# A decoder layer with experts: order of weights, rows and tables at the entry to the expert slots

**Profiler page.** One profiled execution on the slowest core, in us unless ns is written; L12 is line 12 of the kernel. 1 busy time (PEld: TensorE's weight loads), 2 busy tenths in 40 slices (PEclk: granted clock), 3 DMA queues, 4 the chain that ended last, 5 costly groups with the idle time before them and its releaser, 6 DMA issues.

```text
span 686.5 us, 15332 instructions
## 1 busy us (share of the span) xinstructions
PE 605.1 (88%) x4551; PEld 510.8 (74%) x4552; DVE 451.4 (66%) x945; ACT 386.3 (56%) x866; POOL 292.3 (43%) x278
## 2 busy tenths in 40 slices
PE   3999999999999999999687744589999999999981
PEld 2777788877787778887565424489999999999970
DVE  4766989999899999899987542324444453535330
ACT  4657777887778887778878912323333242424210
POOL 1222213332146322365751352546565674747431
PEclk9999999999999999999998765889999999999995
DMA  8700011011111131111331143447474765653522
GB/s 323 260 2 2 32 63 63 32 63 47 47 63 44 51 112 48 62 54 41 97 128 56 33 159 70 116 106 201 85 206 76 206 149 138 150 136 68 91 47 31
DMA packets 26767, 64.50 MB, mean 94 GB/s; under 512 B 5328, under 2 KB 5328, under 8 KB 24656
## 3 DMA queue, kind: packets, MB, share of 16 engines
q1 hardware_dynamic: 17328, 44.19, 18.7%
q0 software_dynamic: 9392, 19.70, 15.2%
HBM read 45.24 MB, written 18.78 MB: 93 GB/s over the span
## 4 chain that ended last, share of the span: by engine, by line
PE 78%; issue 7%; DMA 4%; ACT 4%; DVE 3%; POOL 1%; SPq 0%; POOLq 0%; ACTq 0%; DVEq 0%
PE qk_ps L521 11%; PE qk_ps L523 10%; PE qk_ps L522 10%; PE t L527 6%; PE att L608 4%; PE vp L521 4%; PE vp L523 4%; PE vp L522 4%; PE att L521 3%; PE att L522 3%; PE att L523 3%; PE att L613 3%; PE att L600 3%; PE qk_ps L527 2%; PE att L619 2%
## 5 line engine op out<-in xcount | busy, mean ns | idle before, releaser
L521 PE MATMUL qk_ps<-wbig,xnT_hi 128*128 (+1 forms) x400 | 147.6, 369 | 18.4 <-issue 11.9
L522 PE MATMUL qk_ps<-wbig,xnT_hi 128*128 (+1 forms) x400 | 140.6, 352 | 0.0
L523 PE MATMUL qk_ps<-wbig,xnT_lo 128*128 (+1 forms) x400 | 140.5, 351 | 0.0
L521 PEld LDWEIGHTS qk_ps<-wbig,xnT_hi 128*128 128x128 f32 x400 | 77.3, 193 | 26.3 <-issue 22.1
L523 PEld LDWEIGHTS qk_ps<-wbig,xnT_lo 128*128 128x128 f32 x400 | 77.2, 193 | 5.8
L522 PEld LDWEIGHTS qk_ps<-wbig,xnT_hi 128*128 128x128 f32 x400 | 77.5, 194 | 4.0
L259 POOL TENSOR_TENSOR yT<-num,rden 128x512 f32<-128x512 f32 x16 | 21.4, 1338 | 131.3 <-issue 112.2
L886 ACT ACTIVATE scratch<-att,nb 128x128 f32<-128x128 f32 x256 | 73.6, 393 | 2.7 <-DVE nb L1270 2.7
L1088 ACT ACTIVATE kA<-qk_ps 128x352 f32<-128x352 f32 x34 | 15.8, 464 | 100.1 <-PE qk_ps L523 100.1
L1588 DVE TENSOR_TENSOR qT<-qk_ps,kA 128x352 f32<-128x352 f32 x34 | 17.8, 525 | 81.0 <-ACT kA L1088 81.0
L348 POOL TENSOR_TENSOR holdp<-holdp 128x1 f32<-128x1 f32 x68 | 13.3, 196 | 104.1 <-PE t L527 79.6
(11 more groups left out here) (200 smaller groups left out, 1520.9 us busy)
## 6 DMA issues: line engine op xcount, KB each, us to landing
wraw<-w_moe SPq DMA_DIRECT2D x16, 1088.0 KB, 5.2
vT<-ctxT SPq DMA_DIRECT2D x16, 256.0 KB, 2.7
ctx_rows<-ctx SPq DMA_DIRECT2D x16, 256.0 KB, 3.0
y_out<-xres SPq DMA_DIRECT2D x16, 256.0 KB, 2.1
x3n_rows<-x3n SPq DMA_DIRECT2D x16, 256.0 KB, 2.0
xres<-x SPq DMA_DIRECT2D x2, 1536.0 KB, 13.9
scratch<-w_qkv SPq DMA_DIRECT2D x4, 512.0 KB, 7.7
scratch<-w_qkv SPq DMA_DIRECT2D x1, 1024.0 KB, 11.0
```

The lines of the kernel that those rows point to most:

```text
L521: pe.matmul(dst, hi[:, k, :], w_hi, start=first, stop=False)
L522: pe.matmul(dst, hi[:, k, :], w_lo, start=False, stop=False)
L523: return pe.matmul(dst, lo[:, k, :], w_hi, start=False, stop=last)
```

**Old kernel.**

| | before |
|---|---|
| median of 3 runs | 687.13 us (686.92 to 689.09) |
| profiled execution: time, span | 688.25 us, 686.5 us |
| TensorE busy | 605.1 us (88%) |
| VectorE, ScalarE, GpSimd busy | 451.4, 386.3, 292.3 us |
| TensorE busy, 320 to 340 us | 17.40 of 20 us |
| TensorE busy, 340 to 400 us (the sum of six windows) | 46.38 of 60 us |
| TensorE busy, 400 to 420 us | 4.45 of 20 us |
| TensorE busy, 420 to 460 us | 26.68 of 40 us |
| TensorE busy, 460 to 650 us | 189.96 of 190 us |
| granted TensorE clock, 350 to 370, 370 to 380, 410 to 420, 460 to 650 us | 1.00, 0.66, 0.50, 1.00 |

**Computes.**

```python
x = x + attention(layernorm(x), w_qkv, w_proj)          # 16 heads, rope, softmax
x = x + wkv(w, u, layernorm(x), ctx)                    # recurrence over time, y = (A*p + E*v) / (A*q + E)
x = x + ffn(layernorm(x), Wg, W1, W2, W3)               # 8 experts, each row goes to the best 2

# ffn
scores = x @ Wg.T
topk_s, topk_i = top_k(scores, 2); probs = softmax(topk_s)
for e in range(8):
    h = silu(x @ W1[e].T) * (x @ W2[e].T)               # 352 wide
    y = y + w[..., e:e+1] * (h @ W3[e].T)               # w: probs at the chosen experts, else 0
```

**Patch.** Behind each early silu ScalarE now loads the table set that holds both the natural logarithm and the exponential. SyncE issues the second expert's weights behind the last x3 rows, with other waits; the weights of this expert are split by hand-placed instructions ahead of the main slots rather than within them. The second main slot is gathered into `x3n`, the third into `xn`, each with a column of `idg` of its own. The slot table is computed ahead of the first slot's id, and its entry that asks for a split is masked for expert 0. The streams of all engines are put in another order.

```diff
@@ both splits of the second expert, ahead of the main slots
-        turn_of = (2, 3, 0, 1)
+        turn_of = ((2, 3, 0, 1), (0, 1, 2, 3))
         def rest_of(eng, e, q):
-            eng.wait_ge(s["whi_ok"], turn_of.index(q) + 1)
+            eng.wait_ge(s["whi_ok"], 4 * e + turn_of[e].index(q) + 1)
+            if e == 1:
+                eng.wait_ge(s["proj_ps"], B)
...
             def split_hi(e, q):
-                act.wait_ge(wraw_in[q // 2], 16)
+                if e == 1:
+                    act.wait_ge(s["proj_ps"], B)
+                act.wait_ge(wraw_in[q // 2], 16 * e + 16)
...
+                then(v.scalar_tensor_tensor(out=half2, in0=es, scalar=0.5, in1=half2, op0=ALU.is_gt, op1=ALU.mult))
@@ ScalarE: table set
                 nc.scalar.activation(gsb, qk_ps[:, 0, 0:FH], ACT.Silu).then_inc(s["m_silu"], 1)
+                nc.scalar.preload_act_table_set("natural_log_exp_and_others")
@@ ScalarE: end of the stream
+            take_x3(15)
+            early_silu(2)
+            odds(6)
+            early_weigh(1)
             early_hhi(2)
-            take_x3(15)
-            early_weigh(1)
-            odds(6)
+            split_hi(1, 0)
+            split_hi(1, 1)
             early_weigh(2)
             moe(EARLY, True, False, False)
+            split_hi(1, 2)
+            split_hi(1, 3)
             moe(EARLY + 1, False, True, False)
@@ GpSimd: gathers
+            def second_gather():
+                pool.wait_ge(s["x3_out"], 16 * B)
+                pool.wait_ge(s["x3T_ps"], B)
+                pool.wait_ge(s["m_idg"], 2)
+                nc.gpsimd.indirect_dma_start(x3n[:], None, x3_dram, bass.IndirectOffsetOnAxis(ap=idg[:, 1:2], axis=0)
+                                             ).then_inc(early_in[0], 16)
+
+            def third_gather():
+                pool.wait_ge(s["m_idg"], 3)
+                pool.wait_ge(s["m_xT"], EARLY + 1)
+                nc.gpsimd.indirect_dma_start(xn[:], None, x3_dram, bass.IndirectOffsetOnAxis(ap=idg[:, 2:3], axis=0)).then_inc(s["m_xg"], 16)
...
             first_gather()
             scatter_early(2)
-            moe(EARLY, True, False, False)
+            second_gather()
+            third_gather()
@@ SyncE: loads
             def load_expert(e, half):
-                last = 2 if e == 1 else half + 1
-                sp.wait_ge(wlo_ok[0], 2 * (e - 1) + last)
-                sp.wait_ge(wlo_ok[1], 2 * (e - 1) + last)
-                if e == 1:
+                sp.wait_ge(wlo_ok[0], 2 * (e - 1) + half + 1)
+                sp.wait_ge(wlo_ok[1], 2 * (e - 1) + half + 1)
+                load_half(e, half)
+
+            def load_second(half):
+                if half == 0:
+                    sp.wait_ge(s["m_gu"], EARLY)
+                    sp.wait_ge(wlo_ok[0], 2)
+                    sp.wait_ge(wlo_ok[1], 2)
+                else:
                     sp.wait_ge(s["m_y"], EARLY)
-                load_half(e, half)
+                load_half(1, half)
...
-            load_expert(1, 0)
             x2_to_out(15)
             x3_to_rows(15)
-            load_expert(1, 1)
+            load_second(0)
+            load_second(1)
             slot_rows_in(0)
@@ TensorE
             def moe(k, X, M1, M2):
-                if M1 or M2:
+                if isinstance(k, int) and k == EARLY + 1:
+                    need, par1 = 1, 0
+                elif M1 or M2:
...
-                    pe.wait_ge(s["m_xg"], 16 * (k + (1 - EARLY)))
                     wait_prev(pe, s["m_xlo"], k - EARLY)
-                    turn(t0[:], xn).then_inc(s["m_xT"], 1)
+                    if isinstance(k, int) and k == EARLY + 1:
+                        pe.wait_ge(early_in[0], 32)
+                        turn(t0[:], x3n).then_inc(s["m_xT"], 1)
+                    else:
+                        pe.wait_ge(s["m_xg"], 16 if isinstance(k, int) and k == EARLY else 16 * (k - EARLY))
+                        turn(t0[:], xn).then_inc(s["m_xT"], 1)
...
             gate(15)
+            rank(6)
+            early_turn_h(2)
+            totals()
             early_down(2)
-            rank(6)
-            totals()
             main_x()
             main_gate_up()
+            pe.wait_ge(s["tab_set"], 1)
             slots(pe, moe)
@@ VectorE: end of the stream
             slots_per_expert()
+            slot_table()
             first_id()
-            slot_table()
+            rest_of(dve, 1, 0)
             low_x(EARLY)
             second_id()
+            rest_of(dve, 1, 1)
+            third_id()
+            rest_of(dve, 1, 2)
+            rest_of(dve, 1, 3)
             main_h()
-            next_id(EARLY)
             slots(dve, moe)
```

More of the change, by code:

```diff
@@ L104, in decoder @@
         nslot = sb("nslot", [P, 1], I32)
-        idg = sb("idg", [P, 1], U32)
+        idg = sb("idg", [P, 3], U32)
         first = sb("first", [P, EARLY, 2])
@@ L337, in gather @@
             def gather():
-                nc.gpsimd.indirect_dma_start(xn[:], None, x3_dram, bass.IndirectOffsetOnAxis(ap=idg[:], axis=0)).then_inc(s["m_xg"], 16)
+                nc.gpsimd.indirect_dma_start(xn[:], None, x3_dram, bass.IndirectOffsetOnAxis(ap=idg[:, 0:1], axis=0)).then_inc(s["m_xg"], 16)
             def first_gather():
@@ L358, in moe @@
             def moe(k, X, M1, M2):
-                if X:
-                    wait_prev(pool, s["held_x"], k - EARLY)
+                if X and not (isinstance(k, int) and k < EARLY + 2):
+                    wait_prev(pool, s["held_x"], k - (EARLY + 2))
                     pool.wait_ge(s["m_idg"], k + (2 - EARLY))
@@ L369, in moe @@
                     split_next(nc.gpsimd, k)
-            split_o(14)
             enter(9)
             y_rows(12)
+            split_o(14)
             enter(10)
@@ L376, in _ @@
             y_rows(13)
+            add_ctx(14)
             gather_early(1)
-            add_ctx(14)
             split_o(15)
             gather_early(2)
+            enter(11)
+            y_rows(14)
             add_ctx(15)
-            y_rows(14)
-            enter(11)
             enter(12)
@@ L401, in _ @@
             pool.wait_ge(s["m_sc"], 16 * n)
-            pool.wait_ge(s["m_xg"], 16 * (n + (1 - EARLY)))
+            pool.wait_ge(s["m_xg"], 16 * (n - EARLY))
         @block.sync
@@ L491, in _ @@
             load_first()
+            ctx_rows_in(14)
             first_rows()
-            ctx_rows_in(14)
             x2_to_out(12)
             x3_to_rows(12)
+            ctx_in(14)
             ctx_rows_in(15)
-            ctx_in(14)
             x2_to_out(13)
@@ L820, in main_gate_up @@
             def main_gate_up():
-                pe.wait_ge(s["tab_set"], 1)
                 moe(EARLY + 1, False, True, False)
             score(15)
+            turn_y(12)
+            turn_prob(15, 0)
             proj_o(14)
-            turn_prob(15, 0)
-            turn_y(12)
             turn_prob(15, 1)
-            turn_kn(14)
[L830 to L839, removed]
+            turn_prob(15, 2)
+            turn_prob(15, 3)
+            values_01(15)
+            values_at(15, 2)
+            turn_x3(12)
+            values_at(15, 3)
+            turn_y(13)
+            gate(12)
+            early_x(0)
+            count_picks()
+            turn_kn(14)
             early_gate_up(0)
@@ L842, in _ @@
             proj_o(15)
+            rank(4)
             turn_x3(13)
-            early_turn_h(0)
             early_gate_up(1)
             turn_kn(15)
+            early_turn_h(0)
             gate(13)
             early_x(2)
-            early_turn_h(1)
+            early_down(0)
             turn_y(14)
-            rank(4)
             early_gate_up(2)
             turn_x3(14)
-            early_down(0)
+            early_turn_h(1)
             gate(14)
-            early_turn_h(2)
             turn_y(15)
+            rank(5)
             early_down(1)
-            rank(5)
             turn_x3(15)
             gate(15)
+            rank(6)
+            early_turn_h(2)
+            totals()
             early_down(2)
-            rank(6)
-            totals()
             main_x()
             main_gate_up()
+            pe.wait_ge(s["tab_set"], 1)
             slots(pe, moe)
@@ L1092, in moe @@
                     nc.scalar.activation(xnT_hi[:].rearrange("p k n -> p (k n)"), t0[:], ACT.Copy).then_inc(s["m_xhi"], 1)
-            split_hi(0, 2)
             ratios(13)
+            over_old(13)
             over_new(13)
-            over_old(13)
             exps(15, 0)
@@ L1099, in _ @@
             exps(15, 1)
-            rstd_2(14)
             take_prob(15, 0)
@@ L1103, in _ @@
             take_prob(15, 1)
+            exps(15, 3)
             rstd_3(12)
-            take_kT(14)
             take_prob(15, 2)
-            exps(15, 3)
             invert_den(13)
@@ L1110, in _ @@
             take_x3(12)
+            rstd_2(14)
+            split_hi(0, 2)
             early_xhi(0)
             invert_sums(15)
-            over_new(14)
-            over_old(14)
```

(126 more changed lines are left out.)

**Forecast.** TensorE was taken as nearly saturated on both sides of the stretch between attention and main expert slots, so only its idle time there counts. Gains of 5 + 4 + 10.8, about 20 us, gave 667 us, range 658 to 678 us.

**Outcome.** Faster: a run takes 3.1% less time than it did.

The changed kernel takes 667.25 us in the median of four runs (665.97 to 667.64), the kernel before 688.11 us over the same runs: a ratio of 0.9687, 95% interval 0.9661 to 0.9714, or some 21 us less. The forecast was 667 us.

A forecast was written before the change was run, and what follows sets the result against it.

The forecast's parts named there:

- Tables: ScalarE between 358 and 396 us: one joint load per silu cuts seventeen table loads to about six; 5 us counted.
- First gather: TensorE's 15.5 us wait for the first gathered slot: x3 rows ahead of weights, last ranking earlier; 4 us counted.
- Second gather and split: Main slots: own buffer hides a 3.8 us gather wait, split ahead of slots hides 7.0 us; 10.8 us, nearly all net.
- The other side, late weights in ScalarE's order: Second expert's copies, ahead of gather-releasing work on ScalarE and VectorE, stall on late weights; about 690 us, slower at 0.04.

**Why the forecast held, and which of its terms did not.**

The main cause of the 21 us is twofold. The joint table set behind each early silu gives some 8 us: the kernel before with this line alone takes 679.45 us, 8.6 less, and the changed kernel without it 674.43 us, 7.2 more. The second expert's split ahead of the main slots, with the second gather buffer, gives some 11 us: with both undone the changed kernel takes 677.92 us, 10.7 more (11.1 by the ratios to the kernel before on each chip). What is left of the 20.9 us, 1.2 to 3.0 us, belongs to the rest of the new order, and no run separates it from the uncertainty of the others.

- **Tables, forecast 5 us: right in mechanism, too small in size, and counted wrongly.** The forecast had seventeen loads of 1.28 us before, and six left. The timeline holds fourteen before and six after: eight fewer, 10.2 us of ScalarE, not 14. Yet they brought 7.2 to 8.6 us, not 5. The forecast discounted them because TensorE's idle time there, which it put at 13 us from 345 to 400 us, had other causes too. (The windows give 13.6 us from 340 to 400 us, 10.7 from 345.) It left out that TensorE's granted clock was low among such waits (0.67 from 390 to 400 us): two early products that took 4.57 and 4.52 us before take 2.74 and 2.82 us once only the table load is added.
  The Trainium skill, page "ScalarE: Activation LUTs", section "Table sets: the hidden batching unit", says that the set `natural_log_exp_and_others` serves both functions with one load. The trace agrees: after the load at 359.25 us no other follows until the next silu's at 369.10 us, with a logarithm and an exponential between them.
- **First gather, forecast 4 us: the runs leave 1.2 to 3.0 us for it, and neither reason alone shows.** This step named two reasons. The x3 rows went ahead of the weights: with them put back behind the first half the kernel takes 666.30 us, no change. The last ranking went ahead of the last early product: put back, nothing is lost (662.85 to 667.98 us), and the first gather comes 1.0 us earlier than in a run with the same clock ahead of it. The forecast took the x3 rows' 7.15 us in the chain for what ended the wait. Behind them the gather also needed the slot rows, whose read was issued 0.7 us after the x3 rows had landed. In the changed kernel that read is issued right behind the second half of the weights, which itself waits for the last early product, and lands after 6.6 us where its siblings take 1.7.
  Something was gained all the same. The first gather is issued 12.7 us after the end of the last early product before, 13.05 us with the table load alone, and 7.2 to 9.2 us after it in every trace of the new order, whichever single part is undone. What all of these share, and the kernel before does not, is that the first half of the weights and the x3 rows no longer wait for that product. That this is the cause is not shown: no run puts the wait back. Part of the gain is lost again, since the last early product takes 4.5 to 5.5 us in the new order, beside 2.82 with the table load alone. Whether the slot rows would land sooner ahead of the second half was not tried.
- **Second gather and split, forecast 10.8 us: right in sum, not in its parts.** From the first main slot's products to the fourth's the traces have 35.48 us before and 24.69 after, 10.79 less; with both parts undone the time is 10.7 us longer. But the two waits, 3.8 and 7.0 us, are not two gains that add up. With the split alone undone the time is 5.1 us longer and the 6.9 us wait is back. With the buffer alone undone it is the same (667.23 us), and with the split already undone the buffer is worth 5.6 us more. So by the medians the two parts overlap. A rival is not excluded: in the traces the changed kernel began slot 1 some 2.5 us late at a lower clock, and the kernels with one part undone did not, which would hide as much in each of them. The forecast also named the wrong gather: the 3.8 us were for the third, and the second buffer took them away by letting the third go out earlier.
  Why the buffer shows nothing in the medians beside the early split is open. The traces show one thing that comes with the split: the third expert's weights go out some 10 us behind the first slot's first product, where it was 17 us before. With two buffers the fourth gather goes out within about 1 us of them and takes 6.3 to 8.0 us to land (7.2 in the changed kernel). With one buffer, or with the split in the slots, the two are 3.7 us or more apart, and no gather there takes more than 4.8 us.
- **The sum, 5 + 4 + 10.8.** It met the time because the tables were some 3 us too low and the gather 1 to 3 us too high. That the hit is within 1 us is luck to that extent.
- **The other side, late weights in ScalarE's order.** It did not come: ScalarE waited 1.50 us for the first half at 394.84 us, then idled 7.85 us for an early scatter, both ahead of the first gather's rows.

**What to carry to other kernels.**

When a wait has several things behind it, take the first off and look at what ends it next before counting any of it; here the x3 rows were in the chain, and the slot rows stood right behind. Undo parts together as well as singly: two parts worth 10.7 us together showed 5.1 us and nothing in the medians of the single runs. A run that undoes an order undoes only the order: where the change also moved a wait, that wait needs a run of its own.

**What the runs showed that was not expected.**

The same stretch of the same instructions ran at either level of the clock from one kernel to the next, though the edit lay behind it. Between 350 and 355 us the granted clock was 0.50 (1.2 GHz) in the profile of the changed kernel and of the one with split and buffer undone, and 1.00 (2.4 GHz) with one buffer, with the split back in the slots, with the ranking behind and with the x3 rows behind; without the table load it was 0.70. The first early product took 7.07 us at the lower level in the changed kernel and 4.90 us at the upper, and slot 1 began 2.5 us apart (412.48 us, and 409.99 us with one buffer). Ahead of it TensorE had waited a little more in sum where the clock fell: 0.37, 0.62 and 0.55 us between 346 and 351 us in the changed kernel, against 0.20, 0.17 and 0.66 us with one buffer. That these waits are the cause is not shown.

The 2.5 us did not always reach the fourth slot. It begins at 437.17 us in the changed kernel, at 437.02 us with one buffer and at 436.71 us with the x3 rows behind, the two in which slot 1 began earlier. With the ranking behind it begins at 431.90 us. From slot 1 to slot 4 the traces that keep split and buffer have 22.91 to 26.91 us, so a part of 2 us cannot be read from one pair of traces.
